# A two-layer graph network: single-row fetches on SyncE beside four reorderings of the passes

### What is the reference?

```python
# layer 0: attention over the edges, 4 heads of 32, then a dense block
q, k, v = x @ Wq.T + bq, x @ Wk.T + bk, x @ Wv.T + bv        # per head
alpha = sum(q[dst] * k[src], -1) / sqrt(32)
e = exp(alpha - segment_max(alpha, dst)[dst])
conv = segment_sum(e / segment_sum(e, dst)[dst] * v[src], dst) + x @ Wskip.T + bskip
out2 = layer_norm(conv @ Wout.T + bout + x) * ln1_w + ln1_b
out4 = layer_norm(relu(out2 @ W1.T + b1) @ W2.T + b2 + out2) * ln2_w + ln2_b
x = layer_norm(x + out4)
# layer 1: edge messages
s, v = x[:, :32] @ W_up0, x[:, 32:] (3-vectors) @ W_up1       # "up" table, 128 wide
w = silu(silu(emb(edge_weight) @ w0 + b0) @ w1 + b1) @ w2 + b2   # 4 x 32 per edge
m = [w0*s[src], w1*s[src]*Y, w2*v[src], w3*(v[src].Y)]        # Y: edge direction
out = segment_sum(m, dst) @ W_out
x = layer_norm(x + out)
```

### What does the change do?

The first pass cuts its last 42 quads into a batch of 6 and nine of 4, weighs two quads in four more slots, and issues the sums of a quad ahead of the chain's transposes; the chain reads the turned scores in PSUM instead of a ScalarE copy, and the preparation of weights moves from VectorE to ScalarE and into matmuls. The dense stage has chunks of 1, 4, 4, 4, 4, 4, 3, 1 tiles and works one chunk further ahead. In the second pass the fourth tile of 14 quads is fetched by SyncE, one transfer per row, into a ring of 24 quads (GpSimd still keeps to 16). The output buffer holds all tiles.

```diff
-STARTS = [*range(0, 193, BQ), 198]
+STARTS = [*range(0, 161, BQ), *range(166, 199, 4)]
...
-NCH = -(-N // CW)
+CUTS = [0, 1, 5, 9, 13, 17, 21, 24, 25]
+NCH = len(CUTS) - 1
...
+RING2 = 24
+ROW_QUADS = range(22, 192, 13)
+ROW_CHUNK = 8
+def pool_tiles(q):
+    return [k for k in real_tiles(q) if not (q in ROW_QUADS and k == QT - 1)]
+DOUBLES = (178, 184, 190, 196)
+def weigh_slots():
+    slots, slot = [], 0
+    while len(slots) < NQ:
+        for _ in range(2 if slot in DOUBLES or slot >= NQ + CHAIN else 1):
+            j = len(slots)
+            if j < NQ and slot >= STOPS[batch_of(j)] + CHAIN:
+                slots.append(slot)
+        slot += 1
+    return slots
 def weigh_slot(j):
-    return j + LAG if j < LAST else NQ + (j - LAST) // 2
+    return WEIGH_SLOTS[j]
...
 # SyncE, second pass
+            def fetch_rows(c):
+                i, part = divmod(c, P // ROW_CHUNK)
+                q = ROW_QUADS[i]
+                if part == 0 and q >= RING2:
+                    sp.wait_ge(g_used, q - RING2 + 1)
+                _, numbers = nc.values_load_multi_w_load_instructions(
+                    row_numbers[0:1, c * ROW_CHUNK:(c + 1) * ROW_CHUNK], engines=(ET.SP,), min_val=0, max_val=N - 1,
+                    skip_runtime_bounds_check_because="sources are node numbers")
+                for r in range(ROW_CHUNK):
+                    e = part * ROW_CHUNK + r
+                    sp.dma_start(upr[e:e + 1, q % RING2, QT - 1, :], up_tab[bass.ds(numbers[r], 1), :]).then_inc(single_rows[i % 2], 16)
+            chunks = len(ROW_QUADS) * P // ROW_CHUNK
+            fetched = 0
+            for n in range(NQ // 2):
+                embedding_columns(n)
+                if n == 2:
+                    sp.wait_ge(ld["src"], 32)
+                while n >= 3 and fetched < min(chunks, (n - 2) * 32 // 13):
+                    fetch_rows(fetched)
+                    fetched += 1
...
 # SyncE, output
-                                 last[:, j % 2, 0:len(full), :]).then_inc(fin_out, 16)
+                                 last[:, full[0]:full[-1] + 1, :]).then_inc(fin_out, 16)
...
 # GpSimd, second pass
-                for k in real_tiles(q):
+                for k in pool_tiles(q):
                     t = q * QT + k
                     nc.gpsimd.indirect_dma_start(
-                        upr[:, q % RING, k, :], None, up_tab,
+                        upr[:, q % RING2, k, :], None, up_tab,
...
 # TensorE, first pass
             for q in range(-2, LAST_SLOT):
                 b, step = chain_at(q)
+                for j in added(q):
+                    sums(j)
                 if step == 0:
                     pe.wait_ge(score_ready, STOPS[b])
...
                     queries(q + 1)
-                for j in added(q):
-                    sums(j)
                 if step == 3:
...
 # TensorE, dense stage
-                if j + 1 < NCH:
-                    inverses(j + 1)
+                if j + 2 < NCH:
+                    inverses(j + 2)
...
-                if j + 1 < NCH:
-                    first_out(j + 1)
+                if j + 2 < NCH:
+                    first_out(j + 2)
...
 # ScalarE, chain: the copy of the turned scores is gone
-                if step == 0:
-                    act.wait_ge(scr_mm, b + 1)
-                    if b:
-                        act.wait_ge(probs_mm, b)
-                    nc.scalar.copy(scr[:], ps[:, 3, 0:P]).then_inc(scr_sb, 1)
...
 # VectorE, chain
-                    v.tensor_tensor_scan(fw[:], masks[:, 0:P], scr[:], -BIG, ALU.min, ALU.max).then_inc(local_ready, 1)
+                    v.tensor_tensor_scan(fw[:], masks[:, 0:P], turned_scores, -BIG, ALU.min, ALU.max).then_inc(local_ready, 1)
...
 # VectorE, second pass
-                dve.wait_ge(rows_in[q % RING], gathers_to(NQ - 1 - (NQ - 1 - q % RING) % RING) + gathers_to(q))
+                dve.wait_ge(rows_in[q % RING], rows2_to(q))
+                if q in ROW_QUADS:
+                    i = ROW_QUADS.index(q)
+                    dve.wait_ge(single_rows[i % 2], 16 * P * (i // 2 + 1))
...
 # VectorE, output
                 if j >= 2:
-                    dve.wait_ge(fin_out, 16 * (j - 1))
+                    dve.wait_ge(fin_ready, j - 1)
```

More of the change, by code:

```diff
@@ L76, in chain_at, with shorter, pads_to @@
     return None, None
+def shorter(b):
+    return STOPS[b] - STARTS[b] < (STOPS[b - 2] - STARTS[b - 2] if b >= 2 else BQ)
+def pads_to(b):
+    return sum(shorter(i) for i in range(b + 1))
 def emb_step(q, at):
@@ L161, in build @@
         flag = sb("flag", [P, 2])
-        small = sb("small", [P, CT * NCH * (H + 1)])
-        ones_mean = sb("ones_mean", [P, P])
+        small = sb("small", [P, TABLE_TILES * H])
+        centring = sb("centring", [P, P])
         b2rep = sb("b2rep", [P, QT, D], BF16)
@@ L192, in build @@
         hot_of = hotf.rearrange("p (s t e) -> p s t e", s=HOTS, t=QT)
-        den = small[:, 0:CT * NCH * H].rearrange("p (t h) -> p t h", h=H)
+        den = small[:].rearrange("p (t h) -> p t h", h=H)
         hiddens = hotf[:, 0:8 * QC].rearrange("p (b m n) -> p b m n", b=2, m=4)
         convs = hotf[:, 8 * QC:10 * QC].rearrange("p (b n) -> p b n", b=2)
-        u1 = hotf[:, 10 * QC:11 * QC].rearrange("p (t f) -> p t f", f=D)
-        u2 = hotf[:, 11 * QC:12 * QC].rearrange("p (t f) -> p t f", f=D)
+        u1 = hotf[:, 10 * QC:12 * QC].rearrange("p (b t f) -> p b t f", b=2, f=D)
+        u2 = hotf[:, 15 * QC:16 * QC].rearrange("p (t f) -> p t f", f=D)
         out2T = hotf[:, 12 * QC:14 * QC].rearrange("p (b n) -> p b n", b=2)
@@ L202, in build @@
         z = xT[:, 0:TABLE_TILES * P].rearrange("p (t f) -> p t f", f=D)
-        last = rowsf[:, 0:2 * CW].rearrange("p (b t f) -> p b t f", b=2, f=D)
+        last = rowsf[:, 0:TABLE_TILES * D].rearrange("p (t f) -> p t f", f=D)
         prepared = qwin[:, 2].rearrange("p t f -> p (t f)")
         wskip, wx, const1, wup = [prepared[:, k * P:(k + 1) * P] for k in range(4)]
-        row_l2w, row_l2b, row_b2, row_bout = [qwin[:, 3, k, :] for k in range(4)]
+        row_l2w, row_l2b, row_b2 = [qwin[:, 3, k, :] for k in range(3)]
         bst = fw[:, 0:CT * 6].rearrange("p (t s) -> p t s", s=6)
@@ L210, in build @@
         nshift = bw[:, 72:72 + 6 * CT].rearrange("p (n b t) -> p n b t", n=3, b=2)
-        upr = rowsf[:, 0:RING * QC].rearrange("p (s t f) -> p s t f", s=RING, t=QT)
+        upr = rowsf[:, 0:RING2 * QC].rearrange("p (s t f) -> p s t f", s=RING2, t=QT)
+        row_numbers = qwin[:].rearrange("p b t f -> p (b t f)").bitcast(I32)
         MA = hotf[:, 0:2 * QC].rearrange("p (b t f) -> p b t f", b=2, t=QT)
@@ L248, in build @@
         up_out = slot_sems("up_out", 2)
-        stats, moment, std, inv, shift = (
-            slot_sems("stats", 3), slot_sems("moment", 3), slot_sems("std", 3), slot_sems("inv", 3), slot_sems("shift", 3))
-        e_in = slot_sems("e_in", 2)
+        stats = sem("stats")
+        moment, std, inv, shift = (
+            slot_sems("moment", 3), slot_sems("std", 3), slot_sems("inv", 3), slot_sems("shift", 3))
+        e_in, single_rows = slot_sems("e_in", 2), slot_sems("single_rows", 2)
         h1_mm, h1_sb, h2_mm, h2_sb, w_mm = sem("h1_mm"), sem("h1_sb"), sem("h2_mm"), sem("h2_sb"), sem("w_mm")
@@ L262, in chunk_tiles @@
         def chunk_tiles(j):
-            return range(CT * j, min(CT * (j + 1), TABLE_TILES))
+            return range(CUTS[j], CUTS[j + 1])
         def width(j):
@@ L268, in node_cols @@
         def node_cols(j):
-            return slice(j * CW, j * CW + width(j))
+            return slice(CUTS[j] * P, CUTS[j + 1] * P)
         def count(j):
@@ L275, in gathers_to, with rows2_to @@
             return 16 * sum(len(real_tiles(i)) for i in range(q % RING, q + 1, RING))
+        def rows2_to(q):
+            return gathers_to(NQ - 1 - (NQ - 1 - q % RING) % RING) + 16 * sum(len(pool_tiles(i)) for i in range(q % RING, q + 1, RING))
         def tile_cols(t):
@@ L370, in _ @@
             sp.wait_ge(qe_ready, 200)
-            sp.dma_start(qwin[:, 3].rearrange("p t f -> p (t f)"), a["row_vecs"].partition_broadcast(P)).then_inc(ld["dense"], 16)
+            sp.dma_start(qwin[:, 3, 0:3].rearrange("p t f -> p (t f)"), a["row_vecs"].partition_broadcast(P)).then_inc(ld["dense"], 16)
             for j in range(NCH):
@@ L377, in _, with embedding_columns @@
                              exb[:, j % 2, 0:count(j), :]).then_inc(up_out[j % 2], 16)
-            for n in range(NQ // 2):
+            for b in range(2):
+                sp.wait_ge(up_out[b], 16 * len(range(b, NCH, 2)))
+            sp.dma_start(row_numbers[0:1, 0:len(ROW_QUADS) * P], a["row_src"]).then_inc(ld["src"], 16)
+            def embedding_columns(n):
                 if n >= 2:
@@ L392, in _ @@
                     sp.dma_start(out[full[0] * P:(full[-1] + 1) * P, :].rearrange("(t p) f -> p t f", p=P),
-                                 last[:, j % 2, 0:len(full), :]).then_inc(fin_out, 16)
```

(132 more changed lines are left out.)

19 lines of the change are left out of this document (6 added, 13 removed).

### Where does the old version spend its time?

One profiled execution on the slowest core, in us unless ns is written; L12 is line 12 of the kernel. 1 busy time (PEld: TensorE's weight loads), 2 busy tenths in 40 slices (PEclk: granted clock), 3 DMA queues, 4 the chain that ended last, 5 costly groups with the idle time before them and its releaser, 6 DMA issues. The chain is left out here.

```text
span 3127.8 us, 43200 instructions
## 1 busy us (share of the span) xinstructions
PE 2145.8 (69%) x12653; PEld 1790.4 (57%) x12653; DVE 1673.9 (54%) x4608; ACT 1212.1 (39%) x3019; POOL 1581.6 (51%) x1618
## 2 busy tenths in 40 slices
PE   3365655556655655656687188888888888888885
PEld 3255655555655555556675166666666666666664
DVE  2445544555545545555754155555555555555565
ACT  1344444444444444443334033333333334333343
POOL 5255555555554555555203665555566556656520
PEclk7588877888778888877887578777777778787888
DMA  6244434444343443444101111111111111111100
GB/s 216 82 123 112 118 111 116 113 118 117 110 118 109 117 119 113 114 119 121 63 8 36 44 43 43 43 43 42 43 45 44 41 41 44 44 44 43 43 24 21
DMA packets 211509, 242.78 MB, mean 78 GB/s; under 512 B 42892, under 2 KB 169282, under 8 KB 210892
## 3 DMA queue, kind: packets, MB, share of 16 engines
q0 software_dynamic: 64480, 158.57, 18.6%
q1 hardware_dynamic: 146796, 81.45, 9.0%
HBM read 227.91 MB, written 11.94 MB: 77 GB/s over the span
## 5 line engine op out<-in xcount | busy, mean ns | idle before, releaser
L411 POOL DMA_INDIRECT rows<-kv_tab,src_col x806 | 778.8, 966 | 733.3 <-DVE msg L995 494.0
L426 POOL DMA_INDIRECT rows<-up_tab,src_col x806 | 790.0, 980 | 551.2 <-DVE hots L1275 316.4
L669 PE MATMUL ps<-hotT,hots 128*128 128x128 f32 x3232 | 563.8, 345 | 256.4 <-DVE hots L1282 202.4
L1010 DVE TENSOR_TENSOR acc<-acc,ps 128x256 f32 x808 | 335.7, 416 | 661.4 <-PE ps L477 323.5
L669 PEld LDWEIGHTS ps<-hotT,hots 128*128 128x128 f32 x3232 | 516.8, 251 | 289.9 <-DVE hots L1282 214.5
L1246 DVE TENSOR_TENSOR acc<-acc,ps 128x256 f32 x808 | 334.5, 414 | 305.3 <-PE ps L669 157.7
L477 PE MATMUL ps<-hots,msg 128*128 128x128 f32 x1616 | 369.7, 316 | 89.5 <-DVE msg L995 68.4
L719 ACT COPY hotT<-ps 128x512 f32<-128x512 f32 x202 | 118.0, 584 | 802.3 <-remote 452.9
L477 PE MATMUL ps<-hots,exb 128*128 128x128 f32 x1616 | 356.1, 306 | 1.8 <-issue 1.7
L477 PEld LDWEIGHTS ps<-hots,msg 128*128 128x128 f32 x1616 | 297.4, 229 | 100.8 <-DVE msg L995 77.3
L459 PE MATMUL ps<-consts,hots 128*128 128x128 f32 x808 | 164.5, 339 | 265.1 <-ACT hots L708 186.9
(11 more groups left out here) (163 smaller groups left out, 2631.7 us busy)
## 6 DMA issues: line engine op xcount, KB each, us to landing
qwin<-q_tab SPq DMA_DIRECT2D x808, 64.0 KB
rows<-kv_tab,src_col POOLq DMA_INDIRECT x806
rows<-up_tab,src_col POOLq DMA_INDIRECT x806
hots<-emb_rows SPq DMA_DIRECT2D x202, 16.0 KB
weights<-r_far SPq DMA_DIRECT2D x25, 128.0 KB
emb_rows<-weights SPq DMA_DIRECT2D x25, 128.0 KB
kv_tab<-rows SPq DMA_DIRECT2D x12, 256.0 KB, 2.8
dst_lanes<-in_dst_lanes SPq DMA_DIRECT2D x26, 65.0 KB
```

The lines of the kernel that those rows point to most:

```text
L411: nc.gpsimd.indirect_dma_start(kvr[:, q % RING, k, :], None, kv_tab, bass.IndirectOffsetOnAxis(src_col[:, t:t + 1].bitcast(U32), 0)).then_ ...
L426: nc.gpsimd.indirect_dma_start(upr[:, q % RING, k, :], None, up_tab, bass.IndirectOffsetOnAxis(src_col[:, t:t + 1].bitcast(U32), 0)).then_ ...
L669: mm = pe.matmul(ps[:, 4 + 2 * (q % 2) + k // 2, (2 * (k % 2) + m) * P:(2 * (k % 2) + m + 1) * P], left[:, q % 2, k, :], hot2[:, q % 2, k, ...
L1010: v.tensor_tensor(to, to, ps[:, 4 + 2 * (j % 2) + k // 2, (k % 2) * 256:(k % 2) * 256 + 256] .rearrange("p (m f) -> p m f", m=2), ALU.add) ...
```

### How long did it take before?

| what | value |
| --- | --- |
| median of 3 runs | 3141.12 us |
| profiled execution, its span | 3129.62 us, 3127.8 us |
| granted TensorE clock, mean | 0.787 |
| busy: TensorE, VectorE, ScalarE, GpSimd | 69%, 54%, 39%, 51% |
| first pass | to about 1577 us |
| dense stage | to about 1690 us |
| second pass | to about 3080 us |
| 2300 to 2900 us: TensorE busy, granted clock | 507.63 us, 0.78 |
| a gather of the second pass: busy, gap after it | 0.94 us, 0.30 us |
| SyncE, two query windows (at 615.04 and 619.99 us) | 0.88 us, 1.48 us |
| a four-tile chunk of the dense stage to the next | 13.4 us |

### What did the forecast say?

It took the slot's loop over hots, copy and message to pace the first pass and TensorE to bound the second; -40 + 18 - 10 - 10 - 18 = -60 us gave 3081 us, range 3025 to 3135.

### Faster or slower?

Run time went up by 3.2%.

The changed kernel took 3241.2 us (median of 10 runs, 3222.3 to 3259.06), against 3137.08 us before (10 runs, 3126.22 to 3157.52): ratio 1.0319, 95% interval 1.0287 to 1.0351. Its profiled execution took 3239.37 us, with a span of 3237.6 us and a mean granted clock of 0.786 (0.787 before). Ratios compare executions in the usual, faster state; one execution of a later experiment, the columns on ScalarE's queue, took 4375.07 us and is left out of its ratio, not of its median.

The account below looks back on a forecast made before the run.

Parts of the forecast that it names:

- Rows on SyncE "just inside the pass": Second pass: 1,792 rows at 0.44 to 0.74 us each take SyncE 790 to 1,330 us, just inside the pass.
- The rival forecast: Second pass: rows cost SyncE 0.9 us or more, embedding columns come late, TensorE idles; about 3,300 us; slower had chance 0.10.
- 14 gathers fewer on GpSimd move nothing: Second pass: GpSimd is ahead, so taking 14 gathers of about 1.25 us from it moves nothing on the path.
- Sums of a quad ahead of the chain's transposes, -40 us: First pass: earlier sums fill TensorE's waits and reach VectorE sooner, saving about 40 us.
- Four more chains and the shorter drain, +18 - 10: First pass: four more chains cost VectorE about 18 us; four tile quads fewer for the drain save about 10 us.
- Dense stage, -10 us: Dense stage: a pipeline one chunk deeper, with small chunks at the ends, gives about 10 us back.
- Whole output buffer, -18 us: End of the kernel: the whole buffer removes VectorE's 20.5 us wait for stores, about 18 us net.

### Why was the prediction wrong?

The forecast was 3081 us, faster; the kernel took 3241.2 us. The main cause is the row fetch on SyncE: 1,792 single-row transfers with their addresses in registers took SyncE about 0.8 us each, 1430 us from the first to the last, in a pass that took 1394 us before. With those rows given back to GpSimd and all else of the change kept, the kernel took 3109.6 us, ratio 0.9902 to the kernel before, against 1.0319 with them.

- **Rows on SyncE "just inside the pass".** This step failed. Pairs of transfers that had taken 0.88 to 1.48 us were halved to 0.44 to 0.74 us a row, 790 to 1330 us in all. But such a pair, from its first issue to the end of its second, holds only one step from a transfer to the next, and the steps in those two pairs took 0.56 and 1.48 us. Eight transfers of the same form, with an address in a register, took 9.34 us there, 1.17 us each (SyncE's order of time in the kernel before):

```profile
615.04 9.34 SPq L317 DMA_DIRECT2D qwin<-q_tab  x8
```

Over the first pass of that kernel the 606 steps between transfers of one quad took 0.84 us in the mean, so the trace before already had the price. The rows ran at 0.80 us, and at 0.82 us when the embedding columns were moved to another queue and SyncE didn't wait at all. The rival forecast, a price of 0.9 us or more and 3300 us, had the right mechanism; its chance, within the 0.10 for slower, was too small, because the upper end of the estimate left only 64 us of the 1394 for everything else on that queue.
- **What makes a row dear.** With the same number of transfers from fixed rows of the table, pieces of 24 took 7.7 us in the median instead of 17.3, and the kernel took 0.9963 of the time before. So the work with registers is the price, not the issue alone (that those rows are always the same 128 wasn't separated). It makes three SyncE instructions a row instead of one, and each could be held up: in the first 60 us of the pass, beside gathers back to back, register instructions with medians of 37 and 29 ns took about 700, and 16 rows took 62.46 us, against 16.60 from fixed addresses. With half of the gathers a row took 0.61 us, so the gathers add to the price; by what path isn't shown, nor how much the loads of row numbers weigh by themselves. The profile page shows 49,228 instructions against 43,200, and 1.43 MB on the second instruction queue against 1.06. The Trainium skill, "Runtime: NRT & Kernel Launch", Instruction fetch mechanics, says that engines refill their instruction memory in blocks of 16 KiB, 256 instructions: 6,028 more are an estimated 23.5 blocks, or 0.39 MB, and the 0.37 MB more of the profile page agree. By that, so few refills can't be what stretched most of the 856 steps, of 1,791 from one row to the next, that took over 0.5 us.
- **How the loss came about.** SyncE ran out of time, and whatever stood behind it came late: TensorE waited 190 us for embedding columns. With the columns on ScalarE's queue that wait was 4.4 us, but VectorE waited 115.1 us for rows and the kernel took 3232.52 us. With only every second row fetched the ratio was 0.9971, so the loss goes with SyncE's total, not with the place of the columns; a small disturbance by each transfer isn't excluded, as without rows the ratio was 0.9902, on another chip. The Trainium skill, "Trainium Kernel Development and Optimization", Key Constraints, says that issuing transfers from several engines saves only the issue time of the sequencer; here not even that showed, as the rows took 1462.0 us from the first to the last without the columns and 1430.2 with them.
- **14 gathers fewer on GpSimd move nothing.** Not contradicted: with half of the rows or with fixed ones, where SyncE was no longer last, the kernels took 0.9971 and 0.9963 of the time before, on one chip, no better than 0.9902, on another, with all gathers on GpSimd.
- **Sums of a quad ahead of the chain's transposes, -40 us.** Right: with the rows taken out, putting the sums back cost 46.4 us in the medians and 36.8 us in the first pass of the traced executions. VectorE's wait for sums, 234.8 us in 1000 before, went to 4.7, and TensorE waited 345.8 us for messages instead.
- **Four more chains and the shorter drain, +18 - 10.** Mis-sized: with the sums back in place the first pass ended 28.8 us later than before, not 8. The parts of that weren't tried one by one, and the first pass as a whole gained 7.1 us where the forecast had 32.
- **Dense stage, -10 us.** Wrong: 111.3 us before, 111.4 after. Eight chunks, one deeper in the pipeline, took as long as seven; why wasn't tried.
- **Whole output buffer, -18 us.** Half right: the stretch after the last addition went from 43.1 to 32.1 us. VectorE's 20.5 us of waits for stores became 9.6 us of waits for ScalarE. The chunks of this stage changed too, which wasn't separated.

Without the rows the forecast's other terms came to 26 us (3135.92 to 3109.6) where it had 60.

### What carries over to other kernels?

Work given to an idle queue has to fit that queue's own time: count every instruction that a transfer takes (loads, address, issue), take the price from a steady stream of the same form beside the same neighbours, from issue to issue, and leave room for what already stands in the queue. An indirect gather of 128 rows held GpSimd for 0.94 us; the same rows one by one cost SyncE about 100 us. When several edits land together, take the suspect out and keep the rest: here the rest was worth 1%.

### What was not expected of the hardware?

Single-row transfers from fixed addresses took 0.32 us each on SyncE in the median piece of 24, with row numbers in registers 0.72 us, though the register instructions show medians of only 29 and 37 ns in the trace. Beside gathers back to back, each of SyncE's instructions took about 700 ns.

Gathers issued back to back went with slow work on other engines, too. At the start of the second pass of the kernel before, GpSimd gathered almost without a pause and TensorE was busy 6.25 of 60 us (the view by stretches: PE, PEld, DVE, ACT, POOL busy us, granted clock, DMA share, GB/s):

```profile
1705.00:1765.00 60.00, 6.25 (x28) 4.83 (x27) 3.08 (x10) 0.20 (x1) 45.38 (x49) 0.53 0.21 53
```

From 1690 to 1800 us TensorE was busy 34.75 us with all gathers on GpSimd and no rows on SyncE, and 79.77 us with half of the gathers. With half of the gathers the second pass fell from 1414.3 us (all of them, no rows on SyncE) to 1179.7 us, although GpSimd had waited for ring slots in both. TensorE got through 1834 matmuls in 400 us instead of 1612, at a mean granted clock of 0.85 instead of 0.76. No rows on SyncE:

```profile
1900.00:2300.00 400.00, 337.59 (x1612) 252.30 (x1611) 231.27 (x712) 148.80 (x360) 232.28 (x239) 0.76 0.16 42
```

Half of the gathers:

```profile
1900.00:2300.00 400.00, 344.16 (x1834) 251.63 (x1832) 262.25 (x815) 168.03 (x408) 139.85 (x136) 0.85 0.11 27
```

TensorE was busy about as long in both, 337.59 and 344.16 us, so in this stretch the gain lies mostly in shorter matmuls (0.19 us of busy time each instead of 0.21) at the higher clock; whether fewer gathers raised the clock isn't shown. An engine that waits for ring slots can still cost time while it works; how the gathers hold the others up stays open.
